# Row statistics of the final normalisation: two summing passes on ScalarE in place of VectorE's statistics instructions

### What does this kernel compute?

```python
def _layernorm(x, w, b):
    mu = jnp.mean(x, axis=-1, keepdims=True)
    var = jnp.mean(jnp.square(x - mu), axis=-1, keepdims=True)
    return (x - mu) * jax.lax.rsqrt(var + 1e-12) * w + b
...
out = out.reshape(b, s, h) + hidden_states      # experts' sum + their input
return x + _layernorm(out, ln_w, ln_b)
```

### What does the change do?

ScalarE makes the statistics of a tile: a copying pass that also sums each row, a small operation that turns the sum into minus the mean, and a squaring pass with that as its bias, which sums the squares. The copies and squares themselves go to `passed_on` and are read by nobody. VectorE divides the sum of squares by the width and adds epsilon in one small operation, and `finish` adds the negated mean where it subtracted the mean.

```diff
@@ -290,6 +290,7 @@
         w = Work(r_adj, r2)
         yo = w("yo", [P, 2, D])
         fin = w("fin", [P, 2, D])
+        passed_on = w("passed_on", [P, 2, D])
         w.at = r_adj + 4 * 6 * D
 
         tile_u = w("tile_u", [P, MOE_TILES], I32)
@@ -1506,6 +1507,25 @@
             act.wait_ge(S["nodes_made"], 2)
             for t in range(MOE_TILES):
                 expert_tile(t)
+
+            def end_stats(c, j):
+
+                total, minus_mean, squares = (stats[:, j, n:n + 1] for n in range(3))
+                n = 2 * T + 3 * c
+                act.wait_ge(S[f"x_in{c % 4}"], tail_full(c))
+                act.activation(passed_on[:, 0, :], acc[:, c, :], ACT.Copy, accum_out=total).then_inc(S["f_stat"], 1)
+                if c > 1:
+                    act.wait_ge(S["e_w"], c - 1)
+                act.wait_ge(S["f_stat"], n + 1)
+                act.activation(minus_mean, total, ACT.Copy, scale=-1.0 / D).then_inc(S["f_stat"], 1)
+                if c > 1:
+                    act.wait_ge(S["f_var"], T + c - 1)
+                act.wait_ge(S["f_stat"], n + 2)
+                act.activation(passed_on[:, 1, :], acc[:, c, :], ACT.Square, bias=minus_mean, accum_out=squares)\
+                    .then_inc(S["f_stat"], 1)
+
+            for c in range(T):
+                end_stats(c, c % 2)
 
 
 
@@ -2191,25 +2211,16 @@
                 dve.wait_ge(S["f_rstd"], T + c + 1)
                 if c > 1:
                     dve.wait_ge(S[f"out{j}"], 16 * (c // 2))
-                dve.scalar_tensor_tensor(fin[:, j, :], acc[:, c, :], mv[:, j, 0:1], lnw_bc[:], ALU.subtract, ALU.mult)\
+                dve.scalar_tensor_tensor(fin[:, j, :], acc[:, c, :], stats[:, j, 1:2], lnw_bc[:], ALU.add, ALU.mult)\
                     .then_inc(S["e_w"], 1)
                 dve.wait_ge(S["e_w"], c + 1)
                 dve.scalar_tensor_tensor(fin[:, j, :], fin[:, j, :], rstd[:, j:j + 1], x1in[:, c, :], ALU.mult, ALU.add)\
                     .then_inc(S["e_x"], 1)
 
             def end_body(c, j, conv):
-                i = c // 2 if isinstance(c, int) else conv + 1
-                a = acc[:, ds(c, 1), :].rearrange("p a d -> p (a d)")
-                dve.wait_ge(S[f"x_in{c % 4}"], tail_full(c))
-                settle(dve)
-                for hh in range(2):
-                    m = dve.bn_stats(stats[:, j, 6 * hh:6 * hh + 6], a[:, hh * 512:(hh + 1) * 512])
-                m.then_inc(S["f_stat"], 1)
-                dve.wait_ge(S["f_stat"], 2 * T + 2 * c + 1)
-                settle(dve)
-                dve.bn_aggr(mv[:, j, :], stats[:, j, :]).then_inc(S["f_stat"], 1)
-                dve.wait_ge(S["f_stat"], 2 * T + 2 * c + 2)
-                dve.tensor_scalar(mv[:, j, 1:2], mv[:, j, 1:2], 1e-12, None, ALU.add).then_inc(S["f_var"], 1)
+                dve.wait_ge(S["f_stat"], 2 * T + 3 * c + 3)
+                dve.tensor_scalar(mv[:, j, 1:2], stats[:, j, 2:3], 1.0 / D, 1e-12, ALU.mult, ALU.add)\
+                    .then_inc(S["f_var"], 1)
                 if not (isinstance(c, int) and c == 0):
                     finish(c - 1, 1 - j)
 
```

### What does the profiler show before the change?

One profiled execution on the slowest core, in us unless ns is written; L12 is line 12 of the kernel. 1 busy time (PEld: TensorE's weight loads), 2 busy tenths in 40 slices (PEclk: granted clock), 3 DMA queues, 4 the chain that ended last, 5 costly groups with the idle time before them and its releaser, 6 DMA issues.

```text
span 1800.6 us, 26158 instructions
## 1 busy us (share of the span) xinstructions
PE 1662.5 (92%) x9056; PEld 849.3 (47%) x9056; DVE 982.4 (55%) x1940; ACT 514.4 (29%) x671; POOL 464.1 (26%) x424
## 2 busy tenths in 40 slices
PE   7999999999999998899999999999996699999950
PEld 3454444444455543355555554444443355545520
DVE  6666877855577634468784555443435333333328
ACT  4442323323255521133331224311111122222210
POOL 2212111158744456600000000022222122221112
PEclk9999999999999999999999999999997699999985
DMA  6210110111110155401123676746656667587444
GB/s 240 75 47 24 48 47 24 47 60 57 39 48 25 46 188 202 173 30 47 65 79 118 210 257 250 258 161 222 211 207 246 263 198 212 176 285 246 83 102 178
DMA packets 72351, 247.33 MB, mean 137 GB/s; under 512 B 11968, under 2 KB 12224, under 8 KB 72256
## 3 DMA queue, kind: packets, MB, share of 16 engines
q1 hardware_dynamic: 47920, 173.77, 27.1%
q0 software_dynamic: 24336, 72.29, 13.8%
HBM read 166.03 MB, written 79.99 MB: 137 GB/s over the span
## 4 chain that ended last, share of the span: by engine, by line
PE 78%; DVE 7%; DMA 7%; issue 3%; POOL 3%; ACT 2%; DVEq 0%; SPq 0%; ACTq 0%; POOLq 0%
PE ps L825 14%; PE ps L826 14%; PE ps L827 14%; PE ps L1073 5%; PE ps L1220 3%; PE ps L1221 2%; PE ps L1222 2%; PE ps L835 2%; PE ps L1057 2%; PE ps L1162 2%; PE ps L1161 2%; PE ps L1052 2%; PE ps L1236 2%; PE ps L1234 2%; PE ps L1235 2%
## 5 line engine op out<-in xcount | busy, mean ns | idle before, releaser
L825 PE MATMUL ps<-wslot,act_hi 128*128 128x512 f16 x1280 | 487.3, 381 | 8.9 <-DVE wslot L1534 6.2
L826 PE MATMUL ps<-wslot,act_hi 128*128 128x512 f16 x1280 | 487.2, 381 | 0.0
L827 PE MATMUL ps<-wslot,act_lo 128*128 128x512 f16 x1280 | 487.0, 380 | 0.0
L827 PEld LDWEIGHTS ps<-wslot,act_lo 128*128 128x128 f16 (+1 forms) x1280 | 125.7, 98 | 152.4 <-issue 2.4
L825 PEld LDWEIGHTS ps<-wslot,act_hi 128*128 128x128 f16 (+1 forms) x1280 | 125.6, 98 | 149.6 <-DVE wslot L1534 6.7
L826 PEld LDWEIGHTS ps<-wslot,act_hi 128*128 128x128 f16 (+1 forms) x1280 | 125.6, 98 | 139.6 <-issue 2.1
L628 POOL DMA_INDIRECT bucket_rows<-pay,idx x157 | 173.4, 1105 | 59.3 <-issue 43.9
L621 POOL TENSOR_TENSOR nrm<-ssq,half_pow 128x8 f32<-128x8 f32 x40 | 78.2, 1955 | 236.3 <-DVE ssq L1782 236.0
L792 POOL DMA_INDIRECT sums<-yo,sum_i x27 | 42.9, 1589 | 258.8 <-DVE yo L2159 232.5
L1534 DVE SCALAR_TENSOR_TENSOR wslot<-stage,wslot 128x1024 f16<-128x1024 f32 (+1 forms) x72 | 84.8, 1219 | 12.0 <-ACT wslot L1278 11.8
L1220 PE MATMUL ps<-expert_slots,xT_hi 128*128 x216 | 83.7, 387 | 4.2 <-DVE xT_lo L2150 2.9
(11 more groups left out here) (324 smaller groups left out, 2809.3 us busy)
## 6 DMA issues: line engine op xcount, KB each, us to landing
stage<-in_weights SPq DMA_DIRECT2D x72, 512.0 KB, 4.3
expert_slots<-expert_w SPq DMA_DIRECT2D x8, 4096.0 KB, 18.1
z_prep_in<-in_weights SPq DMA_DIRECT2D x20, 512.0 KB, 5.5
expert_w<-z_prep_out SPq DMA_DIRECT2D x20, 512.0 KB, 3.0
f_prep_in<-in_weights SPq DMA_DIRECT2D x18, 512.0 KB, 9.5
expert_w<-f_prep_out SPq DMA_DIRECT2D x18, 512.0 KB, 5.3
agg_prep_in<-in_weights SPq DMA_DIRECT2D x16, 512.0 KB, 6.8
expert_w<-agg_prep_out SPq DMA_DIRECT2D x16, 512.0 KB, 5.9
```

Source lines behind the costliest of these rows:

```text
L825: pe.matmul(ps[:, b, :], lh, w_at(s, pos, 0, 0, 512), start=(pos == 0), stop=False)
L826: pe.matmul(ps[:, b, :], lh, w_at(s, pos, 1, 0, 512), start=False, stop=False)
L827: m = pe.matmul(ps[:, b, :], ll, w_at(s, pos, 0, 0, 512), start=False, stop=(pos == KC - 1))
```

### What were the times without the change?

| | |
|---|---|
| time, median of 3 | 1799.51 us (1798.55 to 1802.15) |
| profiled execution | 1802.07 us, span 1800.6 us |
| busy, whole span | PE 92%, DVE 55%, ACT 29%, POOL 26% |
| 1731.5 to 1748.0 us | PE 6.03, DVE 3.16, ACT 0.60, POOL 3.10 us busy; 65 GB/s |
| 1748.0 to 1758.3 us | PE 0, DVE 5.93, ACT 0, POOL 2.08 us busy; 350 GB/s |
| 1758.3 to 1800.6 us | PE 0, DVE 34.81, ACT 0, POOL 11.34 us busy; 163 GB/s |

### What happened to the run time?

Run time stayed within half a per cent, down by 0.37%.

The changed kernel takes 1794.10 us, median of 9 runs (1790.08 to 1798.49); the kernel before took 1799.51 (1798.33 to 1804.74). The ratio is 0.9963, 95% interval 0.9952 to 0.9975: 6.7 us less by the ratio, between 4.5 and 8.6; the two medians lie 5.4 us apart. Its profiled execution took 1792.57 us with a span of 1790.7.

The account below looks back on a forecast made before the run. ScalarE was to replace VectorE as the final stage's limit, at 2.9 us a tile against 4.28; ten tiles put the last `finish` at 1783.6 instead of 1793.64, 10 us less: 1789.5 us, range 1786 to 1794.5.

Parts of the forecast that it names:

- VectorE sets the pace of the stage before the change: Final stage: PE has nothing left to do and VectorE sets the pace, at 4.28 us a tile.
- A period of 2.9 us: Final stage: ScalarE's three-operation chain, 2.5 us plus writing out two sums, makes 2.9 us a tile and becomes the limit.
- Ten tiles at the new period: Final stage: ten tiles of statistics take 29.0 us from 1751.97, ending at 1780.97; tile 9's `finish` starts at 1783.6.
- a first store whose delay "the shorter period hides": Final stage: the first store leaves some 2 us later, hidden by the shorter period; stores take 2.6 us to landing.
- The way to end slower: Final stage: a summing pass costs 2.1 us, ScalarE needs 4.5 us a tile, time 1805.5 us; slower given 0.03.

### Why was the prediction right on the side and the range, and where a step missed?

**The main cause.** The kernel is 6.7 us faster (ratio 0.9963, 0.9952 to 0.9975) because VectorE's time per tile of the final stage, which nothing else covered, fell from 4.28 to 2.97 us. This paid for six of the ten tiles only, 6 x 1.31 = 7.9 us of stage in the trace (44.26 to 36.36 us, from the first statistics operation to the end of VectorE's last pass): tile 2, with which these six begin, had to wait for the first store, which landed 13.4 us into the stage in both kernels. With the statistics simply left out for tiles 2 to 9 and nothing given to ScalarE, the stage took 36.19 us, some 0.8 of it by one slow store: what the change brings is VectorE's relief, and ScalarE's part costs 0.2 to 1.0 us of it.

**The number.** The forecast was 1789.5 us, 10 us less, in a range that ended at 1794.5; the median is 1794.10. It lies inside by 0.4 us, and as the steps below show, two errors that nearly cancel helped it there.

**VectorE sets the pace of the stage before the change: right.** The gain lies in this stage, and the engine's work was on the chain that sets the end.

**A period of 2.9 us: right in size, wrong in its reason.** The prediction took ScalarE for the new limit, by adding up its chain: a copying pass with a sum, a tiny operation, a squaring pass with a sum. Waiting for nobody, ScalarE needs 2.55 us, and 2.67 us where two waits that are already met stand in its program. The two read-outs of a sum had been put at 0.19 us each and cost about 0.1, as what follows overlaps with them (the next copying pass starts 0.09 us after the second read-out), and the squaring pass had been put at its length of 1.15 us, where the next pass may start 1.05 us after it. The 2.97 us come from a ring: ScalarE may write the negated mean of tile c only when VectorE's first pass of tile c - 2 has read the old one, and VectorE may go on to tile c - 1 only when the squares of tile c are summed. With four sets of statistics columns in place of two the period fell to 2.75 us with the same work on both engines, ScalarE no longer waited for VectorE, and the stores became the limit. Two errors of opposite sign, 0.2 to 0.35 us too much work and a ring not seen that adds 0.3 to 0.4, gave nearly the measured number. That was luck.

**Ten tiles at the new period, and a first store whose delay "the shorter period hides": this step failed.** It was the missing 2.2 us: the last tile's first pass started 33.77 us into the stage, where the prediction's sum, ten tiles of 2.9 us and the two passes of tile 8, gives 31.6. The result has two buffers, so tile 2 needs the store of tile 0 to have landed. That store lands 13.3 to 13.6 us into the stage in every kernel traced here that issues all ten loads first and uses two buffers: issued 7.0 us in, it took 6.4 us (before), issued 8.1 us in, 5.3 us (after), issued 7.0 us in, 6.6 us (statistics left out for tiles 2 to 9). Until then the DMA engines are full (386 GB/s before, 405 after) with the ten loads and the first two stores, 6.3 MB together. So whatever VectorE saves ahead of tile 2 turns into waiting: 1.36 us before, 2.16 us after the change, 4.93 us with the statistics left out. The prediction took the stores' median of 2.6 us for the first of them, which took 6.4 us before and 5.3 us after; for the stores of tile 2 and later 2.6 us was right, and at a period of 2.97 us none of them was waited for. The first store left 1.1 us later than before, not some 2. The 1.36 us wait was in the trace of the kernel before, and it was the sign that the start of tile 2 would not move. With a third result buffer the wait was gone and the stage took 34.11 us, which is within 0.1 us of what the prediction's sum gives for the whole stage (31.6 + 2.6 for the last tile's two passes). In the changed kernel a queue of its own for that store changed nothing (36.51 us); issuing four of the ten loads later did: the first store took 2.9 us, there was no wait at tile 2, and the stage took 35.03 us.

**The way to end slower**, a summing pass that costs as much as two plain ones, 2.1 us, did not come: the copying pass took 1.04 us with its sum, where a plain pass had taken 1.06, and the squaring pass 1.15 with it and without.

**What stays open.** The whole-kernel ratio gives 6.7 us with 2 us to either side (the medians 5.4), the stage 7.9 us; the difference is inside the interval, and no run tells whether anything ahead of the stage pays for a part of it. Each stage length is that of one execution. Why single stores later in the stage now and then take 3.0 or 3.5 us in place of 2.6 was not tried.

### What carries over to other kernels?

A wait for a buffer that is released at a fixed moment is a pin: work saved ahead of it is lost, so count the periods behind the last such pin, not all of them. Look up the first store's time to landing and not the median, when the loads of the whole stage go out just ahead of it. When work moves to another engine, add up the ring that the reuse of small scratch columns closes, not only each engine's own work; more sets of such columns are nearly free. Here four sets in place of two and a third result buffer together took another 4.3 us off the stage (36.36 to 32.06).

### What did the runs show of the hardware?

The sum over a row costs ScalarE almost nothing on top of the pass. A 128x1024 float32 pass lasted 1.04 us and its read-out is a separate instruction of 0.19 us. What shows of it is about 0.1 us: the operation that needs the sum started 1.16 to 1.18 us after the pass, where one that needs a plain pass started 1.09 us after it, and the next copying pass started 1.15 us after a squaring pass with a sum, where the next pass started 1.05 us after one without (565.43 to 566.48 in the trace before). Writing the pass out as float16 in place of float32 changed neither length (1.04 and 1.15 us).

A wait that is already met is not free on ScalarE. With four sets of statistics columns a tile took it 2.55 us up to tile 3 and 2.67 us from tile 4 on, where two waits for VectorE come into the program, both met long before: 0.06 us each. The kernel with a third result buffer as well shows the same step at the same tile.

GpSimd's power of 128 single values takes 0.55 us while VectorE stands, and 1.5 us where it starts beside one of VectorE's full passes. Changed kernel, GpSimd:

```profile
1761.35 0.55 POOL L807 TENSOR_TENSOR rstd<-mv,mhalf_pow 128x1 f32<-128x1 f32 x1 [1.43 <-DVE mv L2222]
1766.55 1.54 POOL L807 TENSOR_TENSOR rstd<-mv,mhalf_pow 128x1 f32<-128x1 f32 x1 [4.65 <-DVE mv L2222]
```

The first fell into VectorE's wait for the store. It cost nothing here, as the power is needed only a tile later. The Trainium skill, page "GPSIMD Engine Reference", section "Specifications", says that GpSimd's SBUF interfaces are shared with VectorE and that they contend when a VectorE instruction has two SBUF inputs; these passes have two, and the trace agrees, 0.55 against 1.54 us.
